# Group mask of the router on GpSimd, value copies in halves, third weight chunk at unit 2, first max pass from unit 10

### What does this kernel compute?

```python
xn = _layernorm(x, axis=-1)
x = x + attn(xn, Wq, Wk, Wv, Wo, last_k_init, last_v_init) + ffn(xn, gate_w, gate_bias, ...)

# attn: 16 heads of 8, each query sees its own key and the 63 before it
scores = jnp.einsum('blhd,blwhd->blwh', q, k_win) * dh ** (-0.5)
attn = jax.nn.softmax(scores, axis=2)
out = jnp.einsum('blwh,blwhd->blhd', attn, v_win).reshape(b, l, d) @ Wo.T

# ffn: 32 experts in 8 groups of 4
scores = jax.nn.sigmoid(logits)
sc = scores + gate_bias
group_scores = jax.lax.top_k(sc.reshape(-1, G, E // G), 2)[0].sum(-1)
gidx = jax.lax.top_k(group_scores, TKG)[1]            # 4 of 8 groups
masked = jnp.where(smask > 0, sc, jnp.zeros_like(sc)) # smask: the group mask, repeated
tki = jax.lax.top_k(masked, TOPK)[1]                  # 8 experts
tkw = jnp.take_along_axis(scores, tki, axis=1); tkw = tkw / (tkw.sum(-1, keepdims=True) + 1e-20) * SCALE
g = silu(einsum('th,eih->tei', h, w_gate)); u = einsum('th,eih->tei', h, w_up)
routed = jnp.einsum('tei,ehi->th', g * u * combine[:, :, None], w_down)   # plus a shared expert
```

### What does the change do?

The three operations that turn the groups taken into the masked scores leave VectorE's unit 2 and run on GpSimd after the third of the eight clearings of V, with one semaphore in each direction. VectorE has no routing step in unit 2, and the top experts of unit 3 wait for GpSimd. The value fills of block 0 move from units 5 and 6 to 6 and 7, and the copies of each fill are cut in two: two copies in the unit of the fill, three in the next unit ahead of its other copies. The third weight chunk is fetched after the silu of unit 2 and no longer of unit 0; its split moves from unit 4 to 5. The parts of the second block's queries and keys move from unit 7 to 8. The first max pass starts at unit 10 with three fills, then two a unit, and still ends in unit 15.

```diff
-    PARTS_AT = 7
+    PARTS_AT = 8
-    HIGH_AT = {0: 1, 4: 2, 9: 3, 13: 4, 17: 5, 21: 6, 25: 7, 28: 8}
+    HIGH_AT = {0: 1, 5: 2, 9: 3, 13: 4, 17: 5, 21: 6, 25: 7, 28: 8}
...
-    V_AT = {5: (0, 0), 6: (0, 1), 20: (1, 0), 21: (1, 1)}
+    V_AT = {6: (0, 0), 7: (0, 1), 20: (1, 0), 21: (1, 1)}
-    MAX_FROM = {9: 0, 22: 1}
-    MAX_STEP = 2
+    MAX_FROM = {10: 0, 22: 1}
+    MAX_STEPS = ((3, 2, 2, 2, 2, 2), (2, 2, 2, 2, 2, 2, 1))
...
+            def route_group_mask():
+
+                pool.wait_ge(s_rt, 1)
+                pool.tensor_scalar(GR[:, :, 0:NGRP], GR[:, :, 0:NGRP], TAKEN, None, ALU.is_equal).then_inc(s_rm, 1)
+                pool.wait_ge(s_rm, 1)
+                pool.tensor_tensor(MS[:, :, :].rearrange("p t (g a) -> p t g a", g=NGRP),
+                                   SB_[:, :, :].rearrange("p t (g a) -> p t g a", g=NGRP),
+                                   GR[:, :, 0:NGRP].rearrange("p t (g a) -> p t g a", a=1)
+                                   .broadcast_to([P, NTA, NGRP, E // NGRP]), ALU.mult).then_inc(s_rm, 1)
+                pool.wait_ge(s_rm, 2)
+                pool.tensor_scalar(flat(MS), flat(MS), 0.0, None, ALU.add).then_inc(s_rm, 1)
...
                 if n == 0:
-                    values_cleared()
+                    clear_values(0, 3)
+                    route_group_mask()
+                    clear_values(3, SEQ * NQ)
+                    values_ones()
...
-                for w, rows, c, tokens in ((0, later, 0, earlier), (1, whole, 0, whole), (2, earlier, 0, later),
-                                           (2, later, 1, earlier), (3, whole, 1, whole)):
+                halves = (((0, later, 0, earlier), (1, whole, 0, whole)),
+                          ((2, earlier, 0, later), (2, later, 1, earlier), (3, whole, 1, whole)))
+                for w, rows, c, tokens in halves[half]:
...
-                last.then_inc(used("v", b, s)[0], 1)
+                if half == 1:
+                    last.then_inc(used("v", b, s)[0], 1)
...
-                if n == 0:
+                if n == 2:
                     load_weights(2)
...
+                if n - 1 in V_AT:
+                    values(*V_AT[n - 1], 1)
                 for use in beside[n]:
                     if use[0] == "v":
-                        values(use[1], use[2])
+                        values(use[1], use[2], 0)
...
-                link(last)
-
-            def route_group_mask():
-
-                link(v.tensor_scalar(GR[:, :, 0:NGRP], GR[:, :, 0:NGRP], TAKEN, None, ALU.is_equal))
-                link(v.tensor_tensor(MS[:, :, :].rearrange("p t (g a) -> p t g a", g=NGRP),
...
-                link(v.tensor_scalar(flat(MS), flat(MS), 0.0, None, ALU.add))
+                last.then_inc(s_rt, 1)
...
             def route_expert_tops():
 
+                dve.wait_ge(s_rm, 3)
...
-            routing = (route_group_tops, route_groups_taken, route_group_mask, route_expert_tops,
-                       route_experts_taken, route_sums, route_weights)
+            routing = {0: route_group_tops, 1: route_groups_taken, 3: route_expert_tops,
+                       4: route_experts_taken, 5: route_sums, 6: route_weights}
...
-                if n < len(routing):
+                if n in routing:
                     routing[n]()
```

More of the change, by code:

```diff
@@ L126, in attention_and_experts @@
     MAX_FILLS = -(-NT * H // MAX_HEADS)
-    MAX_AT = {n + i: (b, MAX_STEP * i, min(MAX_STEP * (i + 1), MAX_FILLS))
-              for n, b in MAX_FROM.items() for i in range(-(-MAX_FILLS // MAX_STEP))}
+    MAX_AT = {n + i: (b, sum(MAX_STEPS[b][:i]), sum(MAX_STEPS[b][:i + 1]))
+              for n, b in MAX_FROM.items() for i in range(len(MAX_STEPS[b]))}
+    assert all(sum(steps) == MAX_FILLS for steps in MAX_STEPS)
     beside = {n: [] for n in range(UNITS)}
@@ L287, in attention_and_experts @@
         s_rg = sem("route_group_steps")
+        s_rt = sem("route_groups_taken")
+        s_rm = sem("route_mask_steps")
         s_rw = sem("route_weights_done")
@@ L639, in _, with clear_values, values_ones @@
             key_init_parts()
-            def values_cleared():
-                for u in range(SEQ * NQ):
+            def clear_values(u0, u1):
+                for u in range(u0, u1):
                     pool.memset(V[:, u, :], 0.0).then_inc(s_vz, 1)
+            def values_ones():
                 pool.wait_ge(s_vz, SEQ * NQ)
@@ L1004, in front_router, with values @@
                 nc.scalar.activation(flat(SC), before_bank["r", 0][:, 0:NTA * E], ACT.Sigmoid).then_inc(s_br, 1)
-            def values(b, s):
-                if b == 0:
+            def values(b, s, half):
+                if b == 0 and half == 0:
                     act.wait_ge(s_vz, SEQ * NQ)
@@ L1014, in values @@
                     nc.scalar.activation(diag, VI.rearrange("p (g i d) -> p i g d", g=NG, i=HG), copy)
-                else:
+                elif b > 0:
                     act.wait_ge(s_pv, NU * b)
@@ L1214, in route_groups_taken @@
                                            imm_value=TAKEN)
-                link(last)
-            def route_group_mask():
-                link(v.tensor_scalar(GR[:, :, 0:NGRP], GR[:, :, 0:NGRP], TAKEN, None, ALU.is_equal))
-                link(v.tensor_tensor(MS[:, :, :].rearrange("p t (g a) -> p t g a", g=NGRP),
-                                     SB_[:, :, :].rearrange("p t (g a) -> p t g a", g=NGRP),
-                                     GR[:, :, 0:NGRP].rearrange("p t (g a) -> p t g a", a=1)
-                                     .broadcast_to([P, NTA, NGRP, E // NGRP]), ALU.mult))
-                link(v.tensor_scalar(flat(MS), flat(MS), 0.0, None, ALU.add))
+                last.then_inc(s_rt, 1)
             def route_expert_tops():
+                dve.wait_ge(s_rm, 3)
                 for t in range(NTA):
```

### Where does the old version spend its time?

One profiled execution on the slowest core, in us unless ns is written; L12 is line 12 of the kernel. 1 busy time (PEld: TensorE's weight loads), 2 busy tenths in 40 slices (PEclk: granted clock), 3 DMA queues, 4 the chain that ended last, 5 costly groups with the idle time before them and its releaser, 6 DMA issues.

```text
span 141.7 us, 4338 instructions; the slowest of 8 cores (140.0 to 142.0 us)
## 1 busy us (share of the span) xinstructions
PE 130.7 (92%) x1744; PEld 98.4 (69%) x1744; DVE 95.8 (68%) x217; ACT 90.9 (64%) x168; POOL 85.8 (61%) x112
## 2 busy tenths in 40 slices
PE   5999987499979999998989999999999998999990
PEld 5988854488757767674767777777776674777770
DVE  4887989965969986456556455577986547437351
ACT  7798755069946535659848797614536458887840
POOL 7867689800898696595764730843745833666630
PEclk9999999658999999999999999999999999999999
DMA  4999994888999810130003672900200000000003
GB/s 106 205 225 217 236 322 134 206 181 149 199 289 249 279 44 0 15 110 0 5 9 116 153 161 65 238 11 5 56 5 0 0 14 5 0 5 5 0 0 148
DMA packets 20848, 14.76 MB, mean 104 GB/s; under 512 B 6751, under 2 KB 18910, under 8 KB 20830
## 3 DMA queue, kind: packets, MB, share of 16 engines
q1 hardware_dynamic: 19822, 11.95, 36.5%
q10 hardware_dynamic: 1008, 2.56, 6.7%
HBM read 9.27 MB, written 3.77 MB: 92 GB/s over the span
## 4 chain that ended last, share of the span: by engine, by line
PE 72%; DVE 6%; DMA 6%; ACT 4%; issue 3%; POOL 3%; SPq 3%; POOLq 0%; ACTq 0%; DVEq 0%
PE pR L686 11%; PE pR L688 10%; PE pR L687 10%; PE pO L686 7%; PE pR L873 6%; PE pC L793 6%; DMA w_raw<-w_experts 6%; PE pO L687 5%; PE pO L688 5%; PE pF L850 5%; PE pF L756 5%; SPq L431 3%; PE pF L736 2%; DVE GR L1219 2%; POOL maskb L618 2%
## 5 line engine op out<-in xcount | busy, mean ns | idle before, releaser
L590 POOL TENSOR_TENSOR HL<-HID,HH 128x512 fp32r<-128x512 f32 x34 | 43.9, 1291 | 36.7 <-ACT HH L1072 36.7
L1064 ACT ACTIVATE SG<-pR 128x512 f32<-128x512 f32 x34 | 20.2, 597 | 34.2 <-PE pR L688 34.1
L686 PE MATMUL pR<-xh,gu_hi 128*128 128x512 f32 x68 | 30.6, 449 | 3.4 <-DVE HID L1268 2.9
L1268 DVE TENSOR_TENSOR HID<-pR,SG 128x512 f32<-128x512 f32 x34 | 23.4, 689 | 10.8 <-PE pR L688 9.4
L1278 DVE TENSOR_TENSOR HID<-HID,pC 128x512 f32<-128x512 f32 x32 | 21.9, 684 | 12.1 <-PE pC L793 12.1
L688 PE MATMUL pR<-xh,gu_lo 128*128 128x512 f32 x68 | 27.5, 405 | 0.0
L687 PE MATMUL pR<-xl,gu_hi 128*128 128x512 f32 x68 | 27.5, 404 | 0.0
L1072 ACT ACTIVATE HH<-HID 128x512 fp32r<-128x512 f32 x34 | 21.4, 628 | 0.0
L1080 ACT ACTIVATE PT<-pF 128x512 f32<-128x512 f32 x32 | 17.6, 597 | 5.4 <-PE pF L850 5.3
L1257 DVE TENSOR_REDUCE NM<-pF 128x5 f32<-128x480 f32 (+1 forms) x26 | 15.8, 644 | 5.3 <-PE pF L756 5.3
L686 PEld LDWEIGHTS pR<-xh,gu_hi 128*128 128x128 f32 x68 | 13.3, 196 | 7.9 <-issue 4.0
(11 more groups left out here) (131 smaller groups left out, 191.1 us busy)
## 6 DMA issues: line engine op xcount, KB each, us to landing
w_raw<-w_experts ACTq DMA_DIRECT2D x6, 384.0 KB, 4.6
QS<-q_dram SPq DMA_DIRECT2D x4, 384.0 KB, 6.7
KS<-k_dram SPq DMA_DIRECT2D x4, 384.0 KB, 8.2
KS<-k_dram SPq DMA_DIRECT2D x4, 288.0 KB, 8.7
k_dram<-KP SPq DMA_DIRECT2D x4, 256.0 KB, 6.4
w_raw<-w_experts SPq DMA_DIRECT2D x2, 384.0 KB, 7.4
KS<-maskb SPq DMA_DIRECT2D x2, 384.0 KB, 6.1
q_dram<-QP SPq DMA_DIRECT2D x2, 384.0 KB, 7.2
```

The source lines that it names most:

```text
L590: pool.tensor_tensor(HL[:, n % HH_SLOTS, :], HID[:, n % HID_SLOTS, :], HH[:, n % HH_SLOTS, :].bitcast(f32), ALU.subtract).then_inc(s_hl, 1)
L686: nc.tensor.matmul(dst, hi, m_hi, start=start, stop=False)
L1064: nc.scalar.activation(silu_at(n), gate_bank(n)[:, :], ACT.Silu).then_inc(s_sg, 1)
L1268: v.tensor_tensor(HID[:, n % HID_SLOTS, :], up_bank(n)[:, :], silu_at(n), ALU.mult).then_inc(s_h1, 1)
```

### What were the times without the change?

| what | value |
|---|---|
| time, median of 3 runs | 143.74 us (143.26 to 143.91) |
| the profiled execution's own time | 144.65 us |
| its span on the slowest core | 142.0 us (eight cores: 140.0 to 142.0) |
| busy: TensorE, VectorE, ScalarE, GpSimd | 130.7, 95.8, 90.9, 85.8 us |
| chain of waits: TensorE, VectorE, DMA, ScalarE | 72%, 6%, 6%, 4% |
| mean granted TensorE clock of the cores | 0.976 to 0.988 |

### Faster or slower?

The edit cost 3.2% of the run time.

The changed kernel takes 148.12 us against 143.5 us before: the ratio is 1.0324, with a 95% interval of 1.0258 to 1.0391. It is 3.2% slower, where 1.3% faster was forecast.

The account below looks back on a forecast made before the run. TensorE, 92% busy, sets the end, held up by VectorE's mask and the key stacks' landing. Savings of 1.4 and 1.2 us less 0.7 for a third fill give -1.9 us: 141.9 us expected, range 140.8 to 143.6.

Parts of the forecast that it names:

- the sum: Units 3 to 10: -1.4 for passes, -1.2 for the combine weights, +0.7 for a third fill, together -1.9 us.
- VectorE's stall at units 3 to 5: TensorE held up by VectorE's group mask, unit 3's up product read only at 25.84; the move removes about 3 us.
- the gain turns into a wait at unit 10: Units 4 to 9 only reach the key stacks earlier, so the 3 us mostly become a longer wait at unit 10.
- that copy's wait: The 0.82 us wait for the combine weights' copy falls into the stack wait; with the transposes about 1.2 us saved.
- the key stacks land when they did: Before the first max fill: the last load's landing, 36.89 us before, was left where it was.
- meets the last store of the first block's parts: The third chunk leaves the first stores alone but meets the last one; the landing was still left unmoved.
- six passes and the combine wait: Up of unit 9 and gate of unit 10, about 1.4 us, plus combine transposes and copy wait, 1.2, move before the landing.
- a third one: A third fill in unit 10, with its wait for a free bank, costs about 0.7 us.
- the clock falls behind the wait only seldom: A clock fall behind unit 10's wait stood only in the strongest slower case, 144.6 us; slower had chance 0.12.
- this way to a slower kernel: TensorE idles 3 us or more ahead of unit 10, the clock falls, stacks land 1 us later: 144.6 us.
- The standstill of 1.49 us: TensorE's idleness before the first max fill at 37.09 us, waiting for the key stacks' last load, landing at 36.89.

Follow-up runs that it names:

- the fillers: 14 filler products of 128x128 on TensorE in unit 10 before the first max fill, added to block 1 whole and chunk at unit 0; ratio 0.9922.

### Why was the prediction wrong?

**The main cause was not in the sum: the value copies of block 1.** The change cuts the copies of every value fill in two, those of block 1 in units 20 and 21 too. The prediction counted units 3 to 10 alone and gave the split no term. The last three copies give back a PSUM bank, and they moved from unit 21 behind the silu of unit 22, on a ScalarE that was busy with a weight split just then. The second max fill of unit 22 needs this bank and waits 2.47 or 2.48 us on all eight cores. On seven cores the next silu came 4.93 or 4.94 us later where 2.3 us was the rule, and on one, where the clock fell behind the wait, 6.50 us. With this split alone in the kernel before the ratio was 1.0305; with this split alone undone in the changed kernel it fell from 1.0324 to 1.0081. So this split is the main cause, 2.4 of the 3.2%. The Trainium skill ("TensorE: Matmul & The Clock Gate", section "Architectural detail: the array is 16× 32×32, not 1× 128×128") says that ScalarE takes its instructions strictly in order, and the trace agrees: the copies stand behind two weight copies and the silu, 88.49 to 90.76 us.

**That VectorE's stall at units 3 to 5 goes: right.** The up product of unit 3 is read at 22.54 us and not at 25.84, the mask's first operation takes 0.38 us on GpSimd against 2.13 us on VectorE, and the clock at 29 to 31 us is 1.00 where it was 0.50.

**That the gain turns into a wait at unit 10: right, but the wait has a second end.** The early units ran into a standstill of TensorE of 2 to 3.5 us. On four cores it ended with the key stacks. On the other four it ended with ScalarE: seven jobs in a row (silu 9, two parts of the second block, two weight copies, silu 10, the copy of the combine weights) kept it busy from 33.1 to 36.9 us. The prediction's sum put that copy's wait inside the wait for the stacks; on half of the cores it was the bound itself.

**That the key stacks land when they did: wrong.** The prediction said that the third weight chunk, fetched at unit 2, meets the last store of the first block's parts, and priced that at nothing. This store took 4.9 us to land on average over the cores, against 3.65 us before (5.99 and 3.48 on the two slowest cores). So the sync queue issued the first stack load at 24.4 us on average, not 23.4, and the first sequence's last key stack landed at 35.5 us, not 34.4. With block 1's copies whole and the chunk back at unit 0, the store took 3.5 us and the ratio was 0.9972, against 1.0081 with the chunk at unit 2. How much of these 1.1% is the chunk's own is not shown: the two ratios are from two chips, the kernel before differs by 0.4% between them, and in the profiled executions the key stacks landed only 0.4 us earlier on average. The Trainium skill ("DMA: Bandwidth & Descriptors", section "Issuing engines are not separate DMA queues") says that transfers of ScalarE's and of the sync queue run on the same 16 DMA engines and interleave; these numbers agree.

**That six passes and the combine wait are saved, 1.9 us: right in kind, only where the clock stayed up, and in size partly by luck.** With block 1's copies whole and the chunk at unit 0, the three cores whose clock stayed up took 138.3 to 139.2 us and the five others 139.9 to 140.2, where the kernel before took 140.6 us on average over its cores on the same chip. On the changed kernel's core with a clock of 1.00 throughout, unit 11's silu came at 39.34 us, 1.8 us ahead of the 41.1 of most cores before. But those cores had not waited for the stacks. On the core before from which the terms were read, the fills that had waited started at 37.09 us and unit 11's silu at 43.01; after, on the core with the full clock, the two are 2.36 us apart and not 5.92:

```profile
43.01 0.60 ACT L1064 ACTIVATE SG<-pR 128x512 f32<-128x512 f32 x1 [2.20 <-PE pR L688]
```

```profile
36.98 0.61 PE L776 MATMUL pF<-KS,QS 128*32 128x96 bf16 x40 [2.13 <-ACT CTP L1063]
...
39.34 0.60 ACT L1086 ACTIVATE SG<-pR 128x512 f32<-128x512 f32 x1 [2.42 <-PE pR L708]
```

That is 3.6 us: 1.5 for the six passes (1.4 in the sum), 1.75 for the transposes, the fill behind them and the wait for their copy (1.2 in the sum), and 0.3 for one fill more, since the first of unit 10's three fills ran ahead of the wait on this core, where the sum had 0.7 against the change for a third one.

**That the clock falls behind the wait only seldom: wrong.** On six of eight cores of the changed kernel the clock was at 0.50 to 0.57 from 38 to 41 us, and on five of eight with block 1's copies whole and the chunk at unit 0; this is the lower level (1.2 GHz) for most of that stretch. Two cores of the changed kernel that started their second fill at the same time show the price: unit 11's silu came at 39.34 us at full clock and at 40.87 at the low one, 1.5 us. The time is that of the slowest core, so with block 1's copies whole and the chunk at unit 0 only 0.3% is measured of the 1.3% forecast, with an interval (0.9938 to 1.0007) that still holds no change. The prediction had named this way to a slower kernel, 144.6 us, with a longer standstill, a lower clock and stacks 1 us later, but gave everything slower a chance of 0.12. All three came, and with block 1's copies whole the kernel took 1.0081 times the time before, which is 144.7 us.

**The rows were of an unusual core.** The standstill of 1.49 us for the stacks at unit 9 was read from the slowest core of the kernel before; the other seven had none of it. With the mask alone moved to GpSimd the ratio was 1.0032 (0.9995 to 1.007): all eight cores stood idle for 1.05 us or more ahead of unit 9's fills, where seven had not before, and three had the clock at half behind it.

### What carries over to other kernels?

When a helper is changed for one stage, list every stage that calls it: splitting work to spread it delays the last part, and with it the release of the bank, so look for the next user of that PSUM bank and what the releasing engine does in between. Work that only comes earlier to a fixed landing is worth what moves ahead of the landing, less what the clock costs behind the longer standstill, and that price has to be taken on the slowest core and read on all of them. A weight fetch moved out of the way of one transfer lands on another; look which transfer the next long wait hangs on.

### What did the runs show of the hardware that was not expected?

- A standstill of TensorE of 2.0 to 3.5 us was followed by a granted clock of about half on some cores and by no fall on others: in the changed kernel core 0 (2.82 us) had 0.54 from 38 to 41 us, core 4 (2.02 us) 0.57, but core 2 (2.35 us) and core 7 (2.13 us) 1.00. The length alone did not decide it.
- There is a third value of the clock: 0.81, in whole stretches with TensorE busy. With block 1 whole and the chunk at unit 0, all eight cores stood at 0.81 in each window from 23 to 32 us; a pass took 0.43 us there and not 0.39. The Trainium skill ("TensorE: Matmul & The Clock Gate", section "Seeing it yourself") tells of a limit that takes a whole die to 13/16 of the clock once a third core of it runs dense matmuls; 13/16 is 0.81, and the trace of this kernel agrees in that both dies had it whole. With the fillers added it does not: cores 0 and 1 stood at 0.81 from 20 to 32 us, and cores 2 and 3 of the same die at 1.00. Which cores set it off was not tried.
- How long an issue held the sync queue went with its time. In the changed kernel four cores issued their first stack load by 24.0 us, and the first sequence's last key stack then held the queue for 1.2 to 1.35 us and landed at 33.5 to 34.5. The other four issued from 24.4 us on, were held for 3.8 to 5.65 us (core 1, at 27.17) and had it at 36.2 to 37.3. What stood in the way is not shown.
